# Expert outputs accumulated into two sums in device memory, with row number and weights in the gathered row

## The diff under test

The four rows per token in `parts` are replaced by two arrays of one row per token, `sums0` and `sums1`. The scatter of tile i adds into `sums[i % 2]`, and waits for the scatter of tile i-2, which used the same array. The arrays are cleared by 34 transfers from a zero tile, on SyncE behind the first write of `region`'s padding and ahead of the keys of attention tile 2. A row of `region` is now 256 channels, one row number and 16 weights (273 words, before 288), and one transfer per tile brings all of it, into 8 buffers instead of 4; ScalarE picks the weight's column with a register. Padding rows point at 128 spare rows. The working tiles of the loop move to another buffer. The tail reads the two sums by block and does two additions a block.

```diff
-ROW = D + 2 * E
+ROW = D + 1 + E
-XG, YS, META = 4, 4, 8
+XG, YS = 8, 4
-    parts_d = nc.dram_tensor("parts", (TOK * TOPK[1], D), F32).ap()
+    sums_d = [nc.dram_tensor(f"sums{n}", (TOK + P, D), F32).ap() for n in range(2)]
...
             sp.dma_start(region_d[DUMMY:DUMMY + P, :], pad).then_inc(pads_out, 16)
+            for n in range(2):
+                for t in range(NT):
+                    sp.dma_start(sums_d[n][P * t:P * (t + 1), :], pad[:, 0:D]).then_inc(sums_clear, 16)
+                sp.dma_start(sums_d[n][TOK:TOK + P, :], pad[:, 0:D]).then_inc(sums_clear, 16)
             for t in range(2, NT):
                 load_keys(t)
...
             for i in range(TILES):
                 if i >= XG:
                     sp.wait_ge(xt_done, i - XG + 1)
-                if i >= META:
-                    sp.wait_ge(ys_out[i % YS], 16 * ((i - META) // YS + 1))
+                    sp.wait_ge(ys_out[i % 2], 16 * ((i - XG) // 2 + 1))
                 at = sp.value_load(ids[0:1, P + i:P + i + 1], min_val=0, max_val=DUMMY)
-                col = sp.value_load(ids[0:1, 2 * P + i:2 * P + i + 1], min_val=D, max_val=ROW - 2)
-                sp.dma_start(xg[:, i % XG, :], region_d[bass.ds(at, P), 0:D]).then_inc(xg_in[i % XG], 16)
-                sp.dma_start(meta[:, i % META, :], region_d[bass.ds(at, P), bass.ds(col, 2)]).then_inc(xg_in[i % XG], 16)
+                sp.dma_start(xg[:, i % XG, :], region_d[bass.ds(at, P), :]).then_inc(xg_in[i % XG], 16)
...
-            for t in range(NT):
-                src = parts_d[TOPK[1] * P * t:TOPK[1] * P * (t + 1), :].rearrange("(p k) d -> p (k d)", p=P)
-                sp.dma_start(parts[:, t, :], src).then_inc(parts_in[t], 16)
+            for b in range(NBLK):
+                for n in range(2):
+                    sp.dma_start(sums[:, n, TPB * b:TPB * (b + 1), :],
+                                 sums_d[n][BLK * b:BLK * (b + 1), :].rearrange("(t p) d -> p t d", p=P)) \
+                        .then_inc(sums_in[b], 16)
...
+            pool.wait_ge(sums_clear, 16 * 2 * (NT + 1))
             for i in range(TILES):
                 pool.wait_ge(ey_evac, i + 1)
-                pool.wait_ge(xg_in[i % XG], 32 * (i // XG + 1))
+                pool.wait_ge(xg_in[i % XG], 16 * (i // XG + 1))
+                at_least(pool, ys_out[i % 2], 16 * (i // 2))
                 pool.indirect_dma_start(
-                    parts_d, bass.IndirectOffsetOnAxis(ap=meta[:, i % META, 0:1].bitcast(U32), axis=0),
-                    ys[:, i % YS, :], None, bounds_check=TOK * TOPK[1] - 1, oob_is_err=False) \
-                    .then_inc(ys_out[i % YS], 16)
+                    sums_d[i % 2], bass.IndirectOffsetOnAxis(ap=xg[:, i % XG, D:D + 1].bitcast(U32), axis=0),
+                    ys[:, i % YS, :], None, compute_op=ALU.add).then_inc(ys_out[i % 2], 16)
...
+                    col = act.value_load(ids[0:1, 2 * P + j:2 * P + j + 1], min_val=D + 1, max_val=ROW - 1)
+                    act.wait_ge(xg_in[j % XG], 16 * (j // XG + 1))
                     act.activation(ys[:, j % YS], bank[6 + j % 2][:, 0:D], ACT.Copy,
-                                   scale=meta[:, j % META, 1:2]).then_inc(ey_evac, 1)
+                                   scale=xg[:, j % XG, bass.ds(col, 1)]).then_inc(ey_evac, 1)
...
-            for t in range(NT):
-                got = parts[:, t]
-                dve.wait_ge(parts_in[t], 16)
-                chain(dve.tensor_tensor(got[:, 0:2 * D], got[:, 0:2 * D], got[:, 2 * D:4 * D], ALU.add))
-                chain(dve.tensor_tensor(got[:, 0:D], got[:, 0:D], got[:, D:2 * D], ALU.add))
-                last = dve.tensor_tensor(x[:, t, :], x[:, t, :], got[:, 0:D], ALU.add)
-                if t % TPB == TPB - 1:
-                    last.then_inc(combined, 1)
+            for b in range(NBLK):
+                part = slice(TPB * b, TPB * (b + 1))
+                dve.wait_ge(sums_in[b], 32)
+                chain(dve.tensor_tensor(sums[:, 0, part], sums[:, 0, part], sums[:, 1, part], ALU.add))
+                dve.tensor_tensor(x[:, part], x[:, part], sums[:, 0, part], ALU.add).then_inc(combined, 1)
```

More of the change, by code:

```diff
@@ L67 @@
 DUMMY = E * REGION
-ROW = D + 2 * E
-NOWHERE = 1 << 20
+ROW = D + 1 + E
 TILES = (TOK * TOPK[1] + E * (P - 1)) // P
-XG, YS, META = 4, 4, 8
+XG, YS = 8, 4
 C_BASE, C_STEP, C_ROW, C_TILE = 0, E, 2 * E, 2 * E + NT
@@ L113, in retention_mixture_layers @@
         row_buf = arena[:, late:late + NT * ROW].rearrange("p (t n) -> p t n", t=NT)
-        parts = arena[:, 0:NT * TOPK[1] * D].rearrange("p (t n) -> p t n", t=NT)
+        sums = arena[:, 0:2 * NT * D].rearrange("p (n t d) -> p n t d", n=2, t=NT)
         w2 = nc.alloc_sbuf_tensor_at("w2", [P, 2, WCOLS], F32R, offset=arena_at + 4 * E * WEXP)
@@ L193, in retention_mixture_layers @@
         mask = sb("mask", [P, NT, E], BF16)
-        choice = sb("choice", [P, TPB, E])
         placed = sb("placed", [P, TPB, E])
@@ L197, in retention_mixture_layers @@
         place_idx = sb("place_idx", [P, NT, 8], U32)
-        meta = sb("meta", [P, META, 2])
         zeros = sb("zeros", [P, P], BF16)
@@ L208, in retention_mixture_layers @@
         raw = w_raw[:].rearrange("p s n -> p (s n)")
-        xg = raw[:, 0:XG * D].rearrange("p (s n) -> p s n", s=XG)
-        ys = raw[:, XG * D:(XG + YS) * D].rearrange("p (s n) -> p s n", s=YS)
-        xTe, hTe = (raw[:, (XG + YS + 2 * n) * D:(XG + YS + 2 * n + 2) * D].rearrange("p (s n) -> p s n", s=2)
+        xg = raw[:, 0:XG * ROW].rearrange("p (s n) -> p s n", s=XG)
+        held_w = weights[:].rearrange("p a b n -> p (a b n)")
+        ys = held_w[:, 0:YS * D].rearrange("p (s n) -> p s n", s=YS)
+        xTe, hTe = (held_w[:, (YS + 2 * n) * D:(YS + 2 * n + 2) * D].rearrange("p (s n) -> p s n", s=2)
                     for n in range(2))
@@ L297, in retention_mixture_layers @@
         xg_in = [sem(f"xg_in{j}") for j in range(XG)]
-        ys_out = [sem(f"ys_out{j}") for j in range(YS)]
-        parts_in = [sem(f"parts_in{t}") for t in range(NT)]
+        ys_out = [sem(f"ys_out{j}") for j in range(2)]
+        sums_clear = sem("sums_clear")
+        sums_in = [sem(f"sums_in{b}") for b in range(NBLK)]
         xt_done, xt_evac, eup_done, esilu_ready, eh_ready, eht_done, eht_evac, ey_done, ey_evac, combined = (
@@ L407, in _ @@
                     sp.wait_ge(xt_done, i - XG + 1)
-                if i >= META:
-                    sp.wait_ge(ys_out[i % YS], 16 * ((i - META) // YS + 1))
+                    sp.wait_ge(ys_out[i % 2], 16 * ((i - XG) // 2 + 1))
                 at = sp.value_load(ids[0:1, P + i:P + i + 1], min_val=0, max_val=DUMMY)
-                col = sp.value_load(ids[0:1, 2 * P + i:2 * P + i + 1], min_val=D, max_val=ROW - 2)
-                sp.dma_start(xg[:, i % XG, :], region_d[bass.ds(at, P), 0:D]).then_inc(xg_in[i % XG], 16)
-                sp.dma_start(meta[:, i % META, :], region_d[bass.ds(at, P), bass.ds(col, 2)]).then_inc(xg_in[i % XG], 16)
-            for u in range(YS):
-                sp.wait_ge(ys_out[u], 16 * ((TILES - 1 - u) // YS + 1))
-            sp.wait_ge(ey_done, TILES)
-            for t in range(NT):
-                src = parts_d[TOPK[1] * P * t:TOPK[1] * P * (t + 1), :].rearrange("(p k) d -> p (k d)", p=P)
-                sp.dma_start(parts[:, t, :], src).then_inc(parts_in[t], 16)
+                sp.dma_start(xg[:, i % XG, :], region_d[bass.ds(at, P), :]).then_inc(xg_in[i % XG], 16)
+            for n in range(2):
+                sp.wait_ge(ys_out[n], 16 * ((TILES - 1 - n) // 2 + 1))
+            sp.wait_ge(ey_done, TILES)
+            for b in range(NBLK):
+                for n in range(2):
+                    sp.dma_start(sums[:, n, TPB * b:TPB * (b + 1), :],
+                                 sums_d[n][BLK * b:BLK * (b + 1), :].rearrange("(t p) d -> p t d", p=P)) \
+                        .then_inc(sums_in[b], 16)
             for b in range(NBLK):
@@ L695, in _ @@
                     router_exp(3, 3)
+            act.wait_ge(ids_ready, 1)
             for i in range(TILES + 2):
@@ L703, in _ @@
                     act.wait_ge(ey_done, j + 1)
-                    at_least(act, ys_out[j % YS], 16 * (j // YS))
-                    act.wait_ge(xg_in[j % XG], 32 * (j // XG + 1))
+                    if j >= YS:
+                        act.wait_ge(ys_out[j % 2], 16 * ((j - YS) // 2 + 1))
+                    col = act.value_load(ids[0:1, 2 * P + j:2 * P + j + 1], min_val=D + 1, max_val=ROW - 1)
+                    act.wait_ge(xg_in[j % XG], 16 * (j // XG + 1))
                     act.activation(ys[:, j % YS], bank[6 + j % 2][:, 0:D], ACT.Copy,
-                                   scale=meta[:, j % META, 1:2]).then_inc(ey_evac, 1)
+                                   scale=xg[:, j % XG, bass.ds(col, 1)]).then_inc(ey_evac, 1)
         @block.vector
@@ L819, in router_norm @@
                 if ln // 2 == 1:
-                    own = row_buf[:, TPB * j:TPB * (j + 1), D:ROW].rearrange("p t (e c) -> p t e c", c=2)
```

(12 more changed lines are left out.)

## The program it belongs to

```python
x = x + _L0_xattn_ref(_layernorm(x), ctx_2048, ctx_2048, ...)
x = x + _L0_ffn_ref(_layernorm(x), ...)
x = x + _L1_xattn_ref(_layernorm(x), ctx_2048, ctx_2048)   # 16-head attention
x = x + _L1_ffn_ref(_layernorm(x), ...)

def _L1_ffn_ref(x, gate_w, expert_up_w, expert_down_w, shared_up_w, shared_down_w):
    cw = _combine_weights(xt, gate_w)      # [2048, 16], 4 non-zero per token
    out = jnp.zeros_like(xt)
    for e in range(16):
        a = _swiglu(xt @ expert_up_w[e].T)             # 256 -> 176
        out = out + cw[:, e:e + 1] * (a @ expert_down_w[e].T)
    return out + _swiglu(xt @ shared_up_w.T) @ shared_down_w.T
```

## Where the time went without the edit

| | |
|---|---|
| time, median of 3 runs | 979.25 us (974.65 to 980.62) |
| profiled execution | 975.8 us, span 974.0 us, mean granted clock 0.943 |
| TensorE / VectorE / ScalarE / GpSimd busy | 87% / 60% / 37% / 47% |
| expert loop, 760 to 920 us | TensorE busy 159.1 of 160 us, granted clock 1.00 |
| scatter to `parts`: issue, and from issue to landing | 0.98 us, 2.4 us (79 of them) |
| last scatter landed | 942.2 us |
| 16 loads of `parts`, 512 KB each | issued 942.4 to 950.8 us |
| DMA rate while they land | about 410 GB/s |
| 4 stores of the output, 512 KB each | 7.6 us to landing |

### One profiled run, no edit

The page is one execution under the profiler, slowest core; times in us unless marked ns, Lnnn a source line. Parts: engine busy times, 40 slices in busy tenths (PEclk is TensorE's granted clock), DMA queues, the critical chain, the costliest instruction groups (busy, mean ns, idle before and its releaser), DMA issues.

```text
span 974.0 us, 15522 instructions
## 1 busy us (share of the span) xinstructions
PE 844.3 (87%) x4424; PEld 638.8 (66%) x4424; DVE 580.5 (60%) x1339; ACT 359.5 (37%) x721; POOL 459.9 (47%) x476
## 2 busy tenths in 40 slices
PE   5878799999899989999988898788827999999950
PEld 3567686888688867877854465667615777776730
DVE  5489659555855584457468999655713444444438
ACT  3133354455445545544434334223201333332320
POOL 2176446566655465556524442446751334433330
PEclk9999799999999999999998999579968999999985
DMA  9100122332232223323321100382352333333338
GB/s 310 73 1 2 32 81 82 97 98 71 93 91 90 80 82 98 97 85 95 99 71 23 22 20 14 143 365 85 116 188 67 106 102 102 99 103 100 96 101 342
DMA packets 67868, 97.95 MB, mean 101 GB/s; under 512 B 29002, under 2 KB 46542, under 8 KB 67664
## 3 DMA queue, kind: packets, MB, share of 16 engines
q1 hardware_dynamic: 60928, 79.18, 26.3%
q0 software_dynamic: 6864, 17.84, 5.1%
HBM read 74.55 MB, written 24.40 MB: 102 GB/s over the span
## 4 chain that ended last, share of the span: by engine, by line
PE 64%; DVE 23%; issue 4%; DMA 3%; SPq 3%; ACT 3%; POOL 1%; POOLq 0%; DVEq 0%; ACTq 0%
PE psum L1151 11%; PE psum L1152 11%; PE psum L1153 11%; PE psum L1484 9%; PE psum L1503 6%; DVE x L1009 2%; PE psum L1476 2%; PE psum L1493 2%; DVE smax L1001 2%; DVE work L997 2%; DVE h_lo L966 1%; DVE work L953 1%; PE psum L1145 1%; DVE work L956 1%; DVE stats L730 1%
## 5 line engine op out<-in xcount | busy, mean ns | idle before, releaser
L473 POOL TENSOR_TENSOR w_lo<-w_raw,w_hi 128x512 fp32r<-128x512 f32 x88 | 116.0, 1318 | 140.3 <-ACT w_hi L589 140.2
L1151 PE MATMUL psum<-x_hi,w_hi 128*128 128x512 f32 x376 | 152.8, 406 | 0.0
L1153 PE MATMUL psum<-x_hi,w_lo 128*128 128x512 f32 x376 | 150.7, 401 | 0.0
L1152 PE MATMUL psum<-x_lo,w_hi 128*128 128x512 f32 x376 | 150.4, 400 | 0.0
L542 POOL DMA_INDIRECT parts<-w_raw,meta x79 | 77.8, 985 | 139.5 <-ACT w_raw L706 74.0
L953 DVE TENSOR_TENSOR work<-work,weights 128x512 f32<-128x512 f32 x88 | 74.7, 849 | 91.9 <-ACT work L638 91.9
L1484 PE MATMUL psum<-arena,w_raw 128*128 x316 | 108.8, 467 | 1.0 <-issue 0.9
L645 ACT CAST h_hi<-work 128x512 fp32r<-128x512 f32 x88 | 54.6, 621 | 138.5 <-DVE work L956 138.5
L480 POOL TENSOR_TENSOR w_lo<-w_raw,w_hi 128x256 fp32r<-128x256 f32 x88 | 88.5, 1006 | 32.3 <-ACT w_hi L640 32.2
L966 DVE TENSOR_TENSOR h_lo<-work,h_hi 128x512 fp32r<-128x512 f32 x88 | 70.3, 798 | 38.5 <-ACT h_hi L645 36.2
L1153 PEld LDWEIGHTS psum<-x_hi,w_lo 128*128 128x128 f32 x376 | 71.6, 190 | 16.9
(11 more groups left out here) (239 smaller groups left out, 1552.2 us busy)
## 6 DMA issues: line engine op xcount, KB each, us to landing
w_raw<-in_w SPq DMA_DIRECT2D x91, 384.0 KB, 3.1
w_raw<-region SPq DMA_DIRECT2D x79, 128.0 KB, 2.0
arena<-in_wexp SPq DMA_DIRECT2D x16, 608.0 KB, 14.9
arena<-parts SPq DMA_DIRECT2D x16, 512.0 KB, 10.3
region<-xn SPq DMA_DIRECT2D x17, 144.0 KB, 1.8
x<-in_x SPq DMA_DIRECT2D x4, 512.0 KB, 9.3
arena<-in_ctxT SPq DMA_DIRECT2D x4, 512.0 KB, 10.0
arena<-in_ctxV SPq DMA_DIRECT2D x1, 2048.0 KB, 10.2
```

Source lines behind the costliest of these rows:

```text
L473: pool.tensor_tensor(w_lo[:, q, up], w_raw[:, r, up], w_hi[:, q, up], ALU.subtract) \
L1151: pe.matmul(out, a[0], b[0], start=start, stop=False)
L1152: pe.matmul(out, a[0], b[1], start=False, stop=False)
L1153: return pe.matmul(out, a[1], b[0], start=False, stop=stop)
```

## A guess before measuring

The expert loop was taken as bound by TensorE, the tail by VectorE, with zero-writes delaying attention through SyncE's issue slots. The sum was 979 + 14 - 11 - 1 = 981 us, range 966 to 1004.

## Measured

New time over old: 1.011, so slower.

The changed kernel took 985.97 us (median of 20, 978.37 to 992.66) against 975.47 us (median of 20, 970.42 to 980.62) for the kernel before, run beside it: ratio 1.011, 95% interval 1.008 to 1.014, so 10.5 us slower.

A forecast was written before the change was run, and what follows sets the result against it.

The forecast's parts named there:

- the zero-writes: SyncE ahead of the keys of attention tile 2: 34 zero-writes delay attention, 12 to 16 us, taken as 14.
- the tail: After the loop, bound by VectorE: 8 additions of about 1.2 us replace 16 tiles of 1.52 us, minus 11 us.
- the start of the expert loop: Expert loop: a second transfer per tile disappears from SyncE's queue, gaining about 1 us at the loop's start only.
- the accumulating scatter: Expert loop: adding scatter, for which no row has a price; nothing for it in the sum of 981 us.
- within 1%: Whole kernel: time within 1% of the kernel before, chance 0.50; slower by over 1% 0.32, faster 0.18.
- a slot might be 0.39 us: SyncE's queue: at 0.39 us per zero-write instead of 0.53, attention ends 12 us later instead of 16.
- a rival at +40 us: Expert loop: accumulating lands in 5 us, a tile takes 3.0 us, 79 tiles reach 1021 us; slower by over 1% 0.32.
- The condition: Expert loop: scatter i waits for i-2, so 0.98 us issue plus landing must fit 4.98 us; plain landing leaves 1.6.
- The rest of the loop: Expert loop after its start: bound by TensorE at 2.49 us a tile, so it gains nothing.

## Looking back

### Why the forecast came near, and which terms were off

The forecast was 981 us, 2 us over the kernel before, from +14 for the zero-writes, -11 for the tail, -1 for the start of the expert loop and 0 for the accumulating scatter. Measured were 986.0 us, within the range of 966 to 1004, and a change of +10.5 us: slower clear of noise and by 1.1%, just outside the "within 1%" that was held most likely. That the forecast came so near is in part luck. It was counted from 979 us, while the kernel before took 975.5 us beside the changed one, and a gain of some 3 us in the expert loop that nobody forecast offsets part of the two costs that were put too low, the zero-writes and the accumulating scatter.

**Main cause.** The 34 zero-writes that clear the two sums stand on SyncE ahead of the keys of attention tile 2. Put alone into the kernel before, they cost 20.5 us (996.6 against 976.0 us); moved behind the keys of the last tile in the changed kernel they give back 21.6 us (964.4 against 986.0 us), and the rest of the change is then 1.2% faster than before (ratio 0.9875, 0.982 to 0.993). With a scatter that only writes, the same move gives 18.3 us (962.0 against 980.4 us). The change is slower only through where it clears its arrays.

**The zero-writes were put at 14 us; this term failed, by size.** The mechanism was right: each issue costs SyncE a slot, about 1 us of slack, 16 us late if every one costs its slot (34 at 0.53 us less 1 us of slack would be 17); measured 17.0 us of issue and 15.2 us of waiting by TensorE. Two things were wrong. The estimate was shaded down to 14 on the idea that a slot might be 0.39 us, for which the forecast shows no row. And the stall was taken as the whole price: behind it the attention stage of the profiled execution lost another 3.6 us, 1.8 us around a stretch of 10 us with a granted clock of 0.66 and 1.6 us at a second with 0.67, in parts of the stage that have 1.00 in the kernel before; there TensorE, no longer VectorE, set the pace. All four kernels with the 34 zero-writes ahead of the keys show a slow step at the first place (8.2 to 8.6 us from one attention tile to the next); the kernel before, the one with late zero-writes and the one with two large ones take 6.8 us, and the one with late zero-writes and a scatter that only writes takes 7.1. Clock and loss go together in these traces; that the clock causes the loss is argued from the busy times and not tested by itself. Nor is it shown that the wait causes the later low clock: the last-named kernel has 0.66 for 5 us as well, and TensorE's longest wait in the stage ahead of that was 2.8 us, a wait that the kernel before has too.

**What limits such clearing.** SyncE's slots explain the 17.0 us, but they are not the only floor. With the zeros issued as two transfers, the same 4.46 MB landed at 347 GB/s, the issue of the keys behind them began 13.8 us sooner, and TensorE still waited 9.7 us instead of 15.2. While the zeros flowed, SyncE's issue of the first key took 6.26 us instead of 0.60, and the eighth and last key of the tile went out at 524.5 us, 5.9 us sooner than behind the 34 (an estimate: there the eighth is put seven slots of 0.64 us behind 525.92). That trace is the fastest of five runs; their median, 981.9 us, is 17.5 us over that with late zero-writes, and what is lost beyond the 9.7 us of this trace's wait is not explained. The Trainium skill ("DMA: Bandwidth & Descriptors", the section "Two DMAs through the same engine are not ordered") states that within one queue of a DMA engine descriptors start in order. This run agrees: the first key, issued at 512.1 us, landed 11.9 us later at 524.0, just behind the second transfer of zeros (523.8), where undisturbed keys land in 2.0 us.

**The tail, -11 us, was right** in size: 31.8 us from the last scatter's landing to the end became 20.7. The additions were costed at 1.2 us and took 1.22; half the bytes are read. Its limit changed, though. VectorE bound it before; now it waits about 0.5 us for the loads ahead of each block.

**The accumulating scatter, put at 0 with a rival at +40 us if it took 5 us to land, cost 5.6 us** in the changed kernel (986.0 against 980.4 us with a scatter that only writes) and by the medians 2.4 us where the zero-writes are late (964.4 against 962.0), which is not clear of noise: against the kernel before beside them both stand at the same ratio, 0.9875 and 0.9873. The condition was nearly right and misread at one place. Scatter i waits for scatter i-2, so one scatter must be done within two tiles of 2.49 us. For the time of one, issue and landing were added, 0.98 + 2.4 us, but the landing is counted from the start of the issue. So the room was 2.6 us and not 1.6, and the accumulating scatter, with 3.8 us to landing, fits in 4.98. The loop with late zero-writes shows that it fits. TensorE is busy all 40 us of two stretches (the first number behind the length), at a granted clock of 1.00 and a DMA share of 0.67 to 0.68 (the third and second numbers from the end), against a DMA share of 0.37 before:

```profile
760.00:800.00 40.00, 40.00 (x194) 29.61 (x193) 17.58 (x49) 12.66 (x32) 25.07 (x17) 1.00 0.68 110
800.00:840.00 40.00, 40.00 (x194) 29.64 (x193) 17.44 (x49) 12.67 (x32) 25.06 (x17) 1.00 0.67 111
```

In that trace ScalarE waited 66 times for a scatter, 94.6 us in all, and the loop still took 202.4 us against 203.9 before. What the traces show of the addition's cost lies mostly behind the last matmul: from its start to the end of the span 28.8 us, against 25.6 with a plain scatter; in the changed kernel 28.4 against 25.8. The loop took 201.4 and 200.8 us in the two traces with a plain scatter, and 202.4, 203.0, 204.2 and 208.2 us in the four with the addition; the last is the changed kernel's, from one of its slowest executions.

**The start of the loop, -1 us, was right**, for the step it names: from the first transpose to that of the second tile it is 1.0 us in the changed kernel and 2.1 us before, since one transfer a tile is waited for instead of two (0.35 us of waiting against 1.46). The rest of the loop, put at 0, gained too. Against the kernel before with zero-writes, the changed one with the plain scatter is 16.2 us faster, in the medians and in the traces alike: 1.8 us up to the first transpose, which it already had when attention ended (639.1 against 641.2 us) and which no part of the change explains, 4.3 us in the loop with 1.4 of them at its second tile, and 10.1 us in the tail. Which part of the change gives the other 2.9 us was not isolated.

The terms as measured: +20.5 - 16.2 + 5.6 = +9.9 us. Each is the step from one of these kernels to the next, so their sum must come out as the whole change and confirms none of them; it differs from the +10.5 us of the direct comparison only because the kernel before took 976.0 us in one and 975.5 in the other.

**Open.** Whether the addition costs more with the early zero-writes (5.6 us) than with the late ones (2.4 us or less), and why the 20 runs of the changed kernel spread over 14 us (978 to 993); 20 runs of the kernel before spread over 10, and the 4 with late zero-writes, too few to compare, over 4. In its profiled execution the loop took 208.2 us; four arrays to add into instead of two took every wait for a scatter away and the time hardly moved (984.3 us, 978.9 to 992.4), so those waits are not shown to be the cause.

### What to carry to other kernels

Work that clears or prepares something for a late stage is not free because it is small or early: look at what stands behind it in the same queue, and how soon that is needed; here the same 34 transfers cost 20.5 us ahead of the keys and nothing that could be seen 90 us later. Take the length of a stall of TensorE as the least it costs: here 15 us of waiting came with 18 to 22 us of time, and in the traces part of that lies 35 us and more behind the wait, in stretches of low clock. Clearing with fewer, larger transfers does not take the bytes away: what is issued behind them still waits. For an accumulating scatter count the landing from the start of the issue, and compare it with the distance of the scatters that must not overlap; where it fits, most of the cost that the traces here show lies behind the last one (2.6 to 3.2 us).

### What the hardware showed that was not expected

- Addition in the indirect scatter of 128 rows of 1 KB raised GpSimd's issue from 0.96 to 1.56 us and the time to landing from 2.4 to 3.8 us, and the mean busy share of the DMA engines in the loop from 0.37 to about 0.68, at about the same GB/s.
- Small transfers behind large ones in one issuing queue waited for these, and so did their issue: behind 4.46 MB, which flowed at 347 GB/s, the first key of 16 KB took 6.26 us to issue instead of 0.60 and landed 11.9 us after its start instead of 2.0.
- TensorE stood still for 15 us; the granted clock was 0.60 in the 8 us after that, 1.00 from 540 to 575 us, and then 0.66 for 10 us, a mixture of the two levels of 1.2 and 2.4 GHz, 35 us after it had recovered. TensorE had been busy 5.28 of the 7 us ahead of this fall. After the wait of 9.7 us the clock stayed at 1.00 from 540 to 600 us; in the run with late zero-writes and a plain scatter it was 0.66 for 5 us, from 555 us, with no wait of TensorE longer than 2.8 us ahead of it in the stage.
